# Graph attention block on 8 cores: other load order and first tiles in the opening, scores of the next graph one unit sooner, a square root in the tail

## The chip, the cores and the metric

One Trainium2 chip (trn2), eight cores, each with its own eight of the 64 graphs; the cores exchange nothing. The metric is the device time in microseconds of the slowest core. The profile is taken on that core. Engine names: PE is TensorE (PEld its weight loads), DVE is VectorE, ACT is ScalarE, POOL is GpSimd, SP is SyncE, which issues the DMAs.

## The reference

For each graph x of 128 rows and 512 columns, with an adjacency matrix of 128 x 128:

```
h   = relu(layernorm(x))                       # no gain, no bias
e   = attention(q(h), k(h), v(h), adj^T)       # 8 heads of 64, masked softmax
e   = layernorm(e + h) * g1 + b1
n   = attention(q2(h), ek(e), ev(e), adj)
n   = layernorm(h + n) * g2 + b2
out = x + layernorm(n + W2 gelu(W1 n)) * g3 + b3   # 512 -> 2048 -> 512
```

All in float32. q, k, v, q2, ek, ev are linear layers of 512 x 512 with a bias.

## The kernel before, in words

**Tiling.** A core works on two groups of four graphs (GB = 4), 512 rows at a time. A product of such precision is made of three TensorE products: each operand is split into a high half (rounded to the reduced float type) and a low half (the rest), and hi x hi, hi x lo and lo x hi are added in PSUM. A *tile* is one 128 x 512 result: four pieces k of the contraction with three matmuls each, so twelve matmuls; a *half* (`half_tile`, L974) is six of them. Tiles are `("v", b)`, `("q", m)` and so on. The high halves of weights are made by ScalarE for all but w_v (`HI_BY`, L57), whose quarters VectorE and GpSimd make; the low halves by VectorE but for two of w_q, which GpSimd makes (`LO_BY`, L59).

**The order of the work** is written out by hand: `attention_steps(g)` (L90) and `ffn_steps` (L261) make one list of steps, and each engine walks through the same list and takes its own part of each step. So the order in the list is the order in each engine's queue, and an instruction that waits holds back all that stand behind it on that engine. Semaphores tie the engines together.

**The opening** (ahead of the list). SP issues the loads of x blocks 0 to 3, then the four quarters of w_v, then w_q, small rows, w_k, masks, and w_q2 once the low halves of w_v are done (the two share a buffer). Per x block: VectorE takes the statistics, GpSimd makes the factors in three small operations (`norm_factors`, L591), ScalarE applies the norm with the relu, TensorE transposes, ScalarE writes the high half and VectorE the low half (`turn_lo`). TensorE fills its time with `WARM_UPS` and `WARM_BETWEEN` matmuls on the identity (L1021 to L1026). Then come the nine `FIRST_TILES` (L75): v of block 0, four of q, four of k.

**The attention runs.** There are four: group 0 and group 1, two layers each. I call them runs 0, 1, 2 and 3. A run has eight units v = 0 to 7: unit v is graph v // 2 with four heads, the even heads for even v and the odd heads for odd v. The stages of a unit: *scores* on TensorE (one step makes both units of a graph, each parity in its own PSUM bank, the order of the eight head products given by `SCORE_ORDER`, L82); *shift* on VectorE (mask and row maximum in four instructions, then a subtraction); *exp* on ScalarE; *pt*, four transposes on TensorE, copied out of PSUM by ScalarE; *av*, the values, on TensorE; *norm* on VectorE (reciprocal and product), and an addition of h on GpSimd. In step v the list holds scores (even v alone), shift and exp of unit v, and pt, av and norm of unit v - 1. Between pt and av TensorE gets *fillers*: halves of tiles that are needed later, as many as `L0_HALVES` (L83) or `L1_HALVES` say. In run 0 the fillers are three v tiles and four of q2 (`L0_TILES`, L73); two halves of them are left for the *bridge* between the layers, where the eight ek and ev tiles are made while the last graph's rows are normed and turned.

The scores step (L1040 to L1045) waits with `if j == 0: wait(pe, s_masked, unit - 1 + par)`: the bank of a parity may be overwritten only when the former unit of that parity has been masked.

**The end.** After the feed-forward part the last four contraction pieces of group 1 are added block by block (`late_down`). Per block VectorE adds the residual, takes statistics and moments, GpSimd makes the reciprocal of the standard deviation by a power (L650 to L661), VectorE centres; for blocks 0 and 1 (`SHARED_OUTS`, L65) ScalarE scales and GpSimd adds x, for blocks 2 and 3 VectorE does both (L957). SP stores each block.

Of the kernel before, what the change touches and what calls it, by code (L numbers as in the profile page):

```python
# [30 lines left out]
P = 128  # L31
# [27 lines left out]
LO_BY = {"pool": [(1, 2), (1, 3)]}  # L59
# [5 lines left out]
SHARED_OUTS = tuple((GROUPS - 1, b) for b in range(GB - 2))  # L65
# [6 lines left out]
FIRST_SPLITS = {1: 2, 4: 3, 6: 4, 7: 5}  # L72
L0_TILES = (("v", 1), ("q2", 0), ("v", 2), ("q2", 1), ("v", 3), ("q2", 2), ("q2", 3))  # L73
BRIDGE_TILES = (("ev", 0), ("ev", 1), ("ev", 2), ("ek", 0), ("ek", 1), ("ek", 2), ("ek", 3), ("ev", 3))
FIRST_TILES = (("v", 0),) + tuple(("q", m) for m in range(KT)) + tuple(("k", m) for m in range(KT))  # L75
TILES = ([(w, 0, m) for w, m in FIRST_TILES]
         + [(w, 0, m) for w, m in L0_TILES + BRIDGE_TILES] + [(w, 1, m) for w, m in FIRST_TILES]
         + [(w, 1, m) for w, m in L0_TILES + BRIDGE_TILES]
# [3 lines left out]
SCORE_ORDER = ((0, 0), (1, 0), (0, 1), (2, 0), (1, 1), (3, 0), (2, 1), (3, 1))  # L82
L0_HALVES = (2, 1, 2, 1, 2, 1, 2, 1)  # L83
# [6 lines left out]
def attention_steps(g):  # L90
# [38 lines left out]
    for u in range(UNITS):  # L129
# [3 lines left out]
        if u == 0:  # L133
            tiles(L0_TILES)
# [5 lines left out]
        if v % 2 == 0:  # L140
            out.append(("scores", unit))
# [27 lines left out]
        half(L0_HALVES[v] if layer == 0 else 2 if last else L1_HALVES[v])  # L169
# [91 lines left out]
def ffn_steps():  # L261
# [72 lines left out]
def build(nc, x, adj_by_layer, w, cols, bias_rows, n2, w1, w2, ffn_cols, ffn_rows, out):  # L334
# [10 lines left out]
    with ctx:  # L345
# [16 lines left out]
        neg_half = sb("neg_half", [P, 1])  # L362
# [73 lines left out]


        s_const, s_ident0, s_ident, s_ones = sem("s_const"), sem("s_ident0"), sem("s_ident"), sem("s_ones")
        s_bias_ev = sem("s_bias_ev")
# [61 lines left out]
        def _(sp):  # L501

            for b in range(GB):
                dst, landed = (x_row, s_xin) if b < 2 else (h_row, s_xfirst)
                sp.dma_start(dst[b % 2][:, :], x_v[0, b]).then_inc(landed[b % 2], 16)
            for i, kind in enumerate(W_ORDER):
# [4 lines left out]
                if i == 0:  # L511
                    for k in range(KT):
                        sp.dma_start(stage_of[kind][:, k, :], pieces[:, k, :]).then_inc(s_first[k], 16)  # L513
                else:
# [69 lines left out]
        def _(pool):  # L584
            nc.gpsimd.memset(ident[:, :], 0.0).then_inc(s_ident0, 1)
            nc.gpsimd.memset(neg_half[:, :], -0.5).then_inc(s_ident0, 1)
            pool.wait_ge(s_ident0, 2)
# [30 lines left out]
            for step in steps:  # L618
# [31 lines left out]
                elif step[0] == "moments":  # L650
# [4 lines left out]
                    if (g, b - 2) in SHARED_OUTS:  # L655
                        pool.wait_ge(s_scaled, b - 1)
                    else:
                        wait_alone(pool, s_out, n - 1)
# [11 lines left out]
        def _(act):  # L670
# [33 lines left out]
            def evac(n):  # L704
# [11 lines left out]
                nc.scalar.activation(dst, ps_tile[n % 2][:, :], ACT.Identity, bias=bias).then_inc(s_evac[n % 2], 1)  # L716
# [14 lines left out]
            for n in range(len(FIRST_TILES)):  # L731
# [5 lines left out]
            for step in steps:  # L737
# [48 lines left out]

                elif step[0] == "out" and step[1:] in SHARED_OUTS:
# [7 lines left out]
        def _(dve):  # L795
# [36 lines left out]
            def evac(n):  # L832
# [7 lines left out]
                nc.vector.tensor_tensor(dst, ps_tile[n % 2][:, :].rearrange("p (h d) -> p h d", h=H),  # L840
# [10 lines left out]
            for b in range(GB):  # L851
# [316 lines left out]
```

## Time and profile before

| what | before |
|---|---|
| median of 3 runs | 407.97 us (407.29 to 409.8) |
| the profiled execution | 407.63 us |
| its span on the slowest core, core 0 | 405.9 us (403.9 to 405.9 over the cores) |
| TensorE busy | 391.9 us, 97% |
| VectorE busy | 234.2 us, 58% |
| ScalarE busy | 172.7 us, 43% |
| GpSimd busy | 105.4 us, 26% |
| mean granted TensorE clock | 0.997 on core 0 |
| chain that ended last, by engine | PE 85%, DMA 4%, POOL 3%, DVE 3%, ACT 2% |

How to read it: the span runs from the first to the last instruction of a core. Busy time of TensorE is rounded up by the profile, since matmuls overlap and their ends are modelled; where a stretch shows less than its full length, the engine stood idle. Times on the axis are microseconds from the start of the span.

### The profile page before, as it was taken

The numbers are of one execution on the slowest core, as the hardware profiler recorded it, in microseconds if no ns is written. First come the engines' busy times: TensorE is split into PE (matmuls) and PEld (weight loads), VectorE is DVE, ScalarE is ACT, GpSimd is POOL, SyncE is SP. The second block draws the span as 40 slices with busy tenths as digits, with TensorE's granted clock in tenths as the row PEclk, the third lists the DMA queues.
The fourth block names the chain that finished last, engine by engine and source line by source line (L and its number), as shares of the span: only waits on it lengthen the run. The fifth ranks groups of instructions, "written<-read, shape, count | busy, mean of one in ns | idle before, by whom it ended". The sixth has DMA issues, their size and how long they took to land.

```text
span 405.9 us, 6058 instructions; the slowest of 8 cores (403.9 to 405.9 us)
## 1 busy us (share of the span) xinstructions
PE 391.9 (97%) x2132; PEld 329.1 (81%) x2132; DVE 234.2 (58%) x621; ACT 172.7 (43%) x306; POOL 105.4 (26%) x157
## 2 busy tenths in 40 slices
PE   8799999999999999999999999999999999999993
PEld 8588888878888888887888888788888888888882
DVE  4626767561455478965457765763892766322166
ACT  3548456635244557766635676532420111111110
POOL 4400043221023122221002322001980128900016
PEclk9999999999999999999999999999999999999998
DMA  7996001130003143462113423323300014100002
GB/s 197 249 250 237 2 27 28 30 101 0 2 26 98 58 105 105 84 181 51 53 52 78 112 74 78 106 76 130 105 0 0 27 52 94 38 0 2 0 0 103
DMA packets 18317, 30.55 MB, mean 75 GB/s; under 512 B 2032, under 2 KB 4080, under 8 KB 18288
## 3 DMA queue, kind: packets, MB, share of 16 engines
q1 hardware_dynamic: 18288, 30.18, 26.7%
q8 instruction: 17, 0.28, 0.3%
q14 instruction: 12, 0.10, 0.1%
HBM read 27.03 MB, written 3.15 MB: 74 GB/s over the span
## 4 chain that ended last, share of the span: by engine, by line
PE 85%; DMA 4%; POOL 3%; DVE 3%; ACT 2%; issue 1%; SPq 1%; POOLq 0%; DVEq 0%
PE bank L1002 50%; PE bank L1011 19%; PE bank L1068 6%; PE bank L1046 4%; PE bank L1055 4%; DMA proj_ek<-in_w_q 3%; PE bank L971 2%; DMA x_row<-in_ffn_w 1%; ACT row L757 1%; POOL w_q_lo L607 1%; POOL row L667 1%; POOL ln_row L596 1%; POOL var_out L659 0%; SPq L513 0%; ACT w_q_hi L702 0%
## 5 line engine op out<-in xcount | busy, mean ns | idle before, releaser
L633 POOL TENSOR_TENSOR row<-row,h_row 128x256 f32<-128x256 f32 x32 | 24.0, 749 | 135.1 <-DVE row L902 135.1
L784 ACT ACTIVATE proj_k<-bank,bias_up 128x512 f32<-128x512 f32 x24 | 16.6, 690 | 79.7 <-PE bank L1002 79.7
L1002 PE MATMUL bank<-hT_hi,w_q_hi 128*128 128x512 f32 x96 | 39.6, 413 | 1.8 <-DVE w_q_lo L823 1.5
L1002 PE MATMUL bank<-hT_hi,w_q_lo 128*128 128x512 f32 x96 | 37.7, 393 | 0.0
L1002 PE MATMUL bank<-hT_lo,w_q_hi 128*128 128x512 f32 x96 | 37.4, 390 | 0.0
L927 DVE CAST act_hi<-proj_k 128x512 fp32r<-128x512 f32 x24 | 15.0, 624 | 36.5 <-PE bank L1011 36.0
L740 ACT ACTIVATE probT<-bank 128x512 f32<-128x512 f32 x32 | 19.1, 597 | 31.5 <-PE bank L1055 31.2
L884 DVE CUSTOM_DVE_ANT_0 prob<-bank,mask 128x128 f32<-128x128 f32 x128 | 29.4, 286 | 4.3 <-PE bank L1046 4.3
L751 ACT ACTIVATE prob<-prob 128x512 f32<-128x512 f32 x32 | 20.0, 625 | 23.1 <-DVE prob L888 23.1
L896 DVE RECIPROCAL recip<-bank 128x4 f32<-128x4 f32 x32 | 5.6, 176 | 36.1 <-PE bank L1068 35.9
L888 DVE TENSOR_TENSOR prob<-prob,peak 128x512 f32<-128x512 f32 x32 | 23.6, 738 | 1.1
L659 POOL TENSOR_SCALAR var_out<-mv_out 128x1 f32<-128x1 f32 x8 | 5.1, 638 | 69.3 <-DVE mv_out L947 69.3
L1002 PEld LDWEIGHTS bank<-hT_hi,w_q_hi 128*128 128x128 f32 x96 | 18.1, 188 | 6.1 <-issue 1.9
L929 DVE TENSOR_TENSOR act_lo<-proj_k,act_hi 128x512 fp32r<-128x512 f32 x24 | 22.4, 935 | 0.8
L1002 PEld LDWEIGHTS bank<-hT_hi,w_q_lo 128*128 128x128 f32 x96 | 18.0, 188 | 4.1
L1055 PE MATMUL bank<-ident,prob 128*128 128x128 f32 x128 | 20.1, 280 | 0.9 <-ACT prob L751 0.9
L1002 PEld LDWEIGHTS bank<-hT_lo,w_q_hi 128*128 128x128 f32 x96 | 18.1, 189 | 3.1
L1002 PE MATMUL bank<-hT_hi,w_k_hi 128*128 128x512 f32 x48 | 19.4, 403 | 0.0
L1002 PE MATMUL bank<-hT_hi,w_k_lo 128*128 128x512 f32 x48 | 18.9, 393 | 0.0
L1002 PE MATMUL bank<-hT_lo,w_k_hi 128*128 128x512 f32 x48 | 18.7, 390 | 0.0
L1068 PEld LDWEIGHTS bank<-val_ev,probT 128*128 128x128 f32 x128 | 16.8, 191 | 1.3
L1068 PEld LDWEIGHTS bank<-val_v,probT 128*128 128x128 f32 x128 | 16.8, 191 | 1.3
(192 smaller groups left out, 1047.8 us busy)
## 6 DMA issues: line engine op xcount, KB each, us to landing
x_row<-in_ffn_w SPq DMA_DIRECT2D x32, 256.0 KB, 2.9
h_row<-in_x SPq DMA_DIRECT2D x18, 256.0 KB, 2.8
val_v<-in_x SPq DMA_DIRECT2D x8, 256.0 KB, 3.4
x_row<-in_x SPq DMA_DIRECT2D x6, 256.0 KB, 3.6
proj_q<-in_w_v SPq DMA_DIRECT2D x4, 256.0 KB, 6.8
proj_ek<-in_w_q SPq DMA_DIRECT2D x1, 1024.0 KB, 11.7
val_ev<-in_w_k SPq DMA_DIRECT2D x1, 1024.0 KB, 16.6
proj_q<-in_w_q SPq DMA_DIRECT2D x1, 1024.0 KB, 17.1
```

Of the source, the lines that this page charges most:

```text
L633: nc.gpsimd.tensor_tensor(dst, dst, parity_heads(h_row[b % 2][:, :], par), ALU.add).then_inc(s_add, 1)
L740: nc.scalar.activation(probT[:, :], ps_probT[:, :], ACT.Copy).then_inc(s_pt_evac, 1)
L751: nc.scalar.activation(prob[unit % 2][:, :], prob[unit % 2][:, :], ACT.Exp, scale=SCALE).then_inc(s_exp, 1)
L784: nc.scalar.activation(act_f(f), ps_tile[n % 2][:, :], ACT.Gelu, bias=bias_up[:, t:t + 1]).then_inc(s_gelu, 1)
L884: masked = nc.vector.tensor_tensor_reduce(dst[:, j, :], src[:, j, :], mask[layer][:, v // 2, :], 1.0, LOWEST, ALU.add, ALU.max, peak[:, un ...
L888: nc.vector.tensor_tensor(dst, dst, peak[:, unit % 2, :].unsqueeze(2).broadcast_to([P, HU, P]), ALU.subtract).then_inc(s_shift, 1)
L929: nc.vector.tensor_tensor(lo, act_f(f), hi.bitcast(F32), ALU.subtract).then_inc(s_act, 1)
L1002: last = nc.tensor.matmul(ps_tile[n % 2][:, :], lhsT, rhs, start=(k == 0 and i == 0), stop=(k == KT - 1 and i == 2))
L1011: mm = nc.tensor.matmul(ps_down[b][:, :], a[:, b * P:(b + 1) * P], c[t], start=(start and i == 0), stop=(stop and i == 2))
L1046: mm = nc.tensor.matmul(ps_scores[par][:, j * P:(j + 1) * P], q[half, j, b * P:(b + 1) * P], k[half, j, b * P:(b + 1) * P], start=True, st ...
L1055: last = nc.tensor.transpose(ps_probT[:, j * P:(j + 1) * P], prob[unit % 2][:, j * P:(j + 1) * P], ident[:, :])
L1068: last = nc.tensor.matmul(ps_av[par][:, j * HV:(j + 1) * HV], probT[:, j * P:(j + 1) * P], (val_ev if layer else val_v)[:, b, 2 * j + par, ...
```

## The change

It has five parts.

1. SP loads x blocks and w_v quarters in turn: x0, x1, w0, x2, w1, x3, w2, w3, in place of all x and then all of w_v. VectorE's splits of w_v stand between the statistics of the x blocks, and ScalarE takes a turned block's high half ahead of the next block's relu. GpSimd makes the low half of w_v's last quarter too.
2. Three v tiles of group 0 (`OPEN_V = 3`) are made ahead of the q and k tiles, in units of three matmuls (`open_unit`) whose order mixes with the last two turns. The third uses a bank of `ps_av`. Run 0's fillers are then one v tile and four q2 tiles, ten halves; `L0_HALVES[0]` hands out eight of them in the units, 2, 0, 1, 1, 1, 1, 1, 1, and two are kept for the bridge.
3. `SCORE_ORDER` alternates the parities strictly. The scores of units v = 2, 4, 6 move from the head of their own step into the step before, behind its pt and ahead of its fillers.
4. exp of units v > 0 comes directly behind the copy of the transposes, ahead of the two other ScalarE steps (apply, h_again).
5. In the tail of group 1, ScalarE takes a square root (bias eps) and VectorE a reciprocal, in place of GpSimd's power; blocks 0, 1 and 2 are finished by ScalarE and GpSimd, block 3 by VectorE.

```diff
-LO_BY = {"pool": [(1, 2), (1, 3)]}
+LO_BY = {"pool": [(0, 3), (1, 2), (1, 3)]}
...
-SHARED_OUTS = tuple((GROUPS - 1, b) for b in range(GB - 2))
+SHARED_OUTS = tuple((GROUPS - 1, b) for b in range(GB - 1))
...
-FIRST_SPLITS = {1: 2, 4: 3, 6: 4, 7: 5}
-L0_TILES = (("v", 1), ("q2", 0), ("v", 2), ("q2", 1), ("v", 3), ("q2", 2), ("q2", 3))
+OPEN_V = 3
+FIRST_SPLITS = {OPEN_V: 2, OPEN_V + 3: 3, OPEN_V + 5: 4, OPEN_V + 6: 5}
+L0_TILES = ((("q2", 0), ("v", 3), ("q2", 1), ("q2", 2), ("q2", 3)),
+            (("v", 1), ("q2", 0), ("v", 2), ("q2", 1), ("v", 3), ("q2", 2), ("q2", 3)))
...
+FIRST_LOADS = (("x", 0), ("x", 1), ("w", 0), ("x", 2), ("w", 1), ("x", 3), ("w", 2), ("w", 3))
+OPEN_UNITS = ((0, 0), (0, 1), ("turn", 2), (1, 0), (1, 1), ("turn", 3), (0, 2), (1, 2), (0, 3), (1, 3),
+              ) + tuple((b, k) for b in range(2, OPEN_V) for k in range(KT))
...
-SCORE_ORDER = ((0, 0), (1, 0), (0, 1), (2, 0), (1, 1), (3, 0), (2, 1), (3, 1))
-L0_HALVES = (2, 1, 2, 1, 2, 1, 2, 1)
+SCORE_ORDER = tuple((j, par) for j in range(HU) for par in range(2))
+L0_HALVES = ((2, 0, 1, 1, 1, 1, 1, 1), (2, 1, 2, 1, 2, 1, 2, 1))
...
-        if v % 2 == 0:
+        if v == 0:
             out.append(("scores", unit))
         out.append(("shift", unit))
...
             finish(unit - 1)
+        if v:
+            out.append(("exp", unit))
         if v % 2 == 0:
             if v >= 4:
                 out.append(("apply", run, v // 2 - 2))
...
             out.append(("h_again", run, v // 2))
+        if v == 0:
+            out.append(("exp", unit))
         if first and u in (5, 7):
             out.append(("relu_x", (u - 5) // 2))
-        out.append(("exp", unit))
...
-        half(L0_HALVES[v] if layer == 0 else 2 if last else L1_HALVES[v])
+        if v in (1, 3, 5):
+            out.append(("scores", unit + 1))
+        half(L0_HALVES[g][v] if layer == 0 else 2 if last else L1_HALVES[v])
...
     for b in range(GB):
-        out.extend([("late_down", b), ("add_res", 1, b), ("stats", 1, b), ("moments", 1, b)])
-        if b:
-            out.append(("out", 1, b - 1))
-        out.append(("centre", 1, b))
-    out.append(("out", 1, GB - 1))
+        out.extend([("late_down", b), ("add_res", 1, b), ("stats", 1, b), ("moments", 1, b), ("centre", 1, b),
+                    ("invert", 1, b), ("out", 1, b)])
...
-            for b in range(GB):
+            relu_x(0, 0)
+            for b in range(1, GB):
+                turn_hi("h", 0, b - 1)
                 relu_x(b, b, x_row if b < 2 else h_row)
-                if b:
-                    turn_hi("h", 0, b - 1)
...
+                elif step[0] == "moments" and step[1] == 1:
+
+                    n = GB + step[2]
+                    act.wait_ge(s_mv_out, n + 1)
+                    if step[2] == 0:
+                        act.wait_ge(s_ident, 1)
+                    act.wait_ge(s_rstd_out, n - 1)
+                    nc.scalar.activation(std_out[:, n % 2:n % 2 + 1], mv_out[:, n % 2, 1:2], ACT.Sqrt,
+                                         bias=eps[:, :]).then_inc(s_std_out, 1)
...
-            for b in range(GB):
-                ln_x(b, b, s_xin if b < 2 else s_xfirst, 16, x_row if b < 2 else h_row)
+            ln_x(0, 0, s_xin, 16)
+            ln_x(1, 1, s_xin, 16)
             split_first(0)
+            turn_lo("h", 0, 0)
+            ln_x(2, 2, s_xfirst, 16, h_row)
             split_first(1)
-            turn_lo("h", 0, 0)
+            turn_lo("h", 0, 1)
+            ln_x(3, 3, s_xfirst, 16, h_row)
             split_first(2)
-            turn_lo("h", 0, 1)
             turn_lo("h", 0, 2)
-            split_first(3)
             turn_lo("h", 0, 3)
...
+                elif step[0] == "invert":
+
+                    g, b = step[1:]
+                    dve.wait_ge(s_std_out, b + 1)
+                    if b >= 2:
+                        dve.wait_ge(s_scaled, b - 1)
+                    nc.vector.reciprocal(rstd_out[:, b % 2:b % 2 + 1], std_out[:, b % 2:b % 2 + 1]).then_inc(s_rstd_out, 1)
...
+            def open_unit(b, k):
+
+                pe.wait_ge(s_turn_lo[("h", 0)], b + 1)
+                wait_lo(pe, 0, k)
+                for i, (a, c) in enumerate(((0, 0), (0, 1), (1, 0))):
+                    last = nc.tensor.matmul(tile_bank(b)[:, :], hT[a][:, k, b * P:(b + 1) * P], (w_hi, w_lo)[c]["v"][:, k, :],
+                                            start=(k == 0 and i == 0), stop=(k == KT - 1 and i == 2))
+                if k == KT - 1:
+                    last.then_inc(s_tile, 1)
...
+            for b in range(2):
                 pe.wait_ge(s_relu, b + 1)
-                turn(("h", 0), b, (x_row if b < 2 else h_row)[b % 2])
-                if b < GB - 1:
-                    warm(WARM_BETWEEN)
-            for n in range(len(FIRST_TILES)):
+                turn(("h", 0), b, x_row[b])
+                warm(WARM_BETWEEN)
+            for b, k in OPEN_UNITS:
+                if b == "turn":
+                    pe.wait_ge(s_relu, k + 1)
+                    turn(("h", 0), k, h_row[k % 2])
+                else:
+                    open_unit(b, k)
+            for n in range(OPEN_V, len(OPEN_TILES)):
                 half_tile(n, 0)
                 half_tile(n, 1)
```

## Rows read from the trace of the kernel before

**Rows 1.** The page's first part: busy time, share of the span, instructions of each engine.
```profile
PE 391.9 (97%) x2132; PEld 329.1 (81%) x2132; DVE 234.2 (58%) x621; ACT 172.7 (43%) x306; POOL 105.4 (26%) x157
```

**Rows 2.** Windows: start:end, length, busy by engine (count), clock, DMA share, GB/s.
```profile
10.00:20.00 10.00, 7.44 (x40) 5.55 (x38) 6.89 (x12) 5.42 (x10) 4.81 (x6) 1.00 0.99 253
...
147.00:178.00 31.00, 31.00 (x216) 27.10 (x216) 26.97 (x100) 22.31 (x41) 9.98 (x20) 1.00 0.46 114
```

**Rows 3.** Waits of TensorE: who waits for whom, total us, times, longest.
```profile
PE bank L1002 <- DVE w_q_lo L823: 1.5, 1, 1.5
...
PE bank L1055 <- ACT prob L751: 0.9, 2, 0.6
```

**Rows 4.** Timeline of VectorE in run 0: start, us, instruction, [idle before <- releaser].
```profile
53.21 0.18 DVE L896 RECIPROCAL recip<-bank 128x4 f32<-128x4 f32 x1 [1.75 <-PE bank L1068]
...
54.61 0.08 DVE L884 DVE_READ_ACCUMULATOR2_ANT peak<- 128x1 f32 x1
54.73 0.69 DVE L888 TENSOR_TENSOR prob<-prob,peak 128x512 f32<-128x512 f32 x1
```

**Rows 5.** Timeline of TensorE at the same place.
```profile
53.01 0.61 PE L1055 MATMUL bank<-ident,prob 128*128 128x128 f32 x4
53.37 0.47 PE L1002 MATMUL bank<-w_v_hi,hT_hi 128*128 128x512 f32 x1
```

**Rows 6.** The chain of waits in run 0: start, us, piece (scores, two halves, values).
```profile
47.80 1.19 PE bank L1046 x16
...
49.58 2.76 PE bank L1002 x12
52.33 0.84 PE bank L1068 x8
```

**Rows 7.** The page's costliest groups: the exponential; busy us, mean ns, idle before.
```profile
L751 ACT ACTIVATE prob<-prob 128x512 f32<-128x512 f32 x32 | 20.0, 625 | 23.1 <-DVE prob L888 23.1
```

**Rows 8.** Timeline of TensorE: the last wait of the opening.
```profile
20.63 0.50 PE L1002 MATMUL bank<-hT_hi,w_q_hi 128*128 128x512 f32 x1 [0.28 <-POOL w_q_lo L607]
```

**Rows 9.** Timeline of ScalarE, VectorE and GpSimd in the opening.
```profile
5.91 0.81 ACT L673 ACTIVATE x_row<-x_row,ln_next 128x512 f32<-128x512 f32 x1 [3.90 <-POOL ln_next L598]
...
8.09 0.60 ACT L683 ACTIVATE hT_hi<-bank 128x512 fp32r<-128x512 f32 x1
...
7.78 0.66 DVE L797 BATCH_NORM_STATS2 st_x<-h_row 128x6 f32<-128x512 f32 x1
...
9.75 0.43 DVE L829 CAST w_v_hi<-proj_q 128x512 fp32r<-128x512 f32 x1
10.21 0.69 DVE L823 TENSOR_TENSOR w_v_lo<-proj_q,w_v_hi 128x512 fp32r<-128x512 f32 x1
...
9.98 0.28 POOL L594 TENSOR_SCALAR var_x<-mv_x 128x1 f32<-128x1 f32 x1
...
11.51 0.47 POOL L598 TENSOR_SCALAR ln_next<-mv_x,ln_next 128x1 f32<-128x1 f32 x1 [0.17 <-POOL ln_next L596]
11.92 1.12 POOL L614 CAST w_v_hi<-proj_q 128x512 fp32r<-128x512 f32 x1
```

**Rows 10.** Timeline of GpSimd: its two low halves of w_q.
```profile
17.98 2.60 POOL L607 TENSOR_TENSOR w_q_lo<-proj_ek,w_q_hi 128x512 fp32r<-128x512 f32 x2 [4.93 <-ACT w_q_hi L702]
```

**Rows 11.** Timeline of VectorE in the tail.
```profile
393.42 0.69 DVE L934 TENSOR_TENSOR row<-bank,row 128x512 f32<-128x512 f32 x1
...
396.14 0.69 DVE L934 TENSOR_TENSOR row<-bank,row 128x512 f32<-128x512 f32 x1
...
400.48 0.18 DVE L947 BATCH_NORM_AGGREGATE mv_out<-st_out 128x2 f32<-128x6 f32 x1 [0.20 <-DVE st_out L940]
...
402.55 0.75 DVE L963 SCALAR_TENSOR_TENSOR row<-row,rstd_out,val_v 128x512 f32<-128x512 f32 x1 [0.52 <-DVE row L955]
```

**Rows 12.** Timeline of ScalarE: its two table loads.
```profile
0.72 1.28 ACT L673 ACT_TABLE_LOAD   x1 [0.72 <-PEq L1158]
244.94 1.28 ACT L780 ACT_TABLE_LOAD   x1
```

More of the change, by code:

```diff
@@ L133, in attention_steps @@
         if u == 0:
-            tiles(L0_TILES)
+            tiles(L0_TILES[g])
         if u == LAYER_UNITS:
@@ L361, in build @@
         val_v = sb("val_v", [P, GB, H, HV])
-        neg_half = sb("neg_half", [P, 1])
+        neg_half, eps, std_out = sb("neg_half", [P, 1]), sb("eps", [P, 1]), sb("std_out", [P, 2])
         col, ffn_col, bias_up = sb("col", [P, 6, KT]), sb("ffn_col", [P, 2, KT]), sb("bias_up", [P, FT])
@@ L435, in build, with tile_bank @@
         ps_down = ps_scores + ps_av
+        def tile_bank(n):
+            return ps_av[n - 2] if 2 <= n < OPEN_V else ps_tile[n % 2]
         s_const, s_ident0, s_ident, s_ones = sem("s_const"), sem("s_ident0"), sem("s_ident"), sem("s_ones")
-        s_bias_ev = sem("s_bias_ev")
+        s_bias_ev, s_std_out = sem("s_bias_ev"), sem("s_std_out")
         s_first = [sem(f"s_first{k}") for k in range(KT)]
@@ L501, in _ @@
         def _(sp):
-            for b in range(GB):
-                dst, landed = (x_row, s_xin) if b < 2 else (h_row, s_xfirst)
-                sp.dma_start(dst[b % 2][:, :], x_v[0, b]).then_inc(landed[b % 2], 16)
+            first_pieces = w["v"].rearrange("(k p) n -> p k n", p=P)
+            for what, i in FIRST_LOADS:
+                if what == "x":
+                    dst, landed = (x_row, s_xin) if i < 2 else (h_row, s_xfirst)
+                    sp.dma_start(dst[i % 2][:, :], x_v[0, i]).then_inc(landed[i % 2], 16)
+                else:
+                    sp.dma_start(stage_of["v"][:, i, :], first_pieces[:, i, :]).then_inc(s_first[i], 16)
             for i, kind in enumerate(W_ORDER):
@@ L510, in _ @@
                 pieces = w[kind].rearrange("(k p) n -> p k n", p=P)
[L511 to L514, printed above, removed]
+                if i > 0:
                     sp.dma_start(stage_of[kind], pieces).then_inc(s_stage[i % 3], 16)
@@ L586, in _ @@
             nc.gpsimd.memset(neg_half[:, :], -0.5).then_inc(s_ident0, 1)
-            pool.wait_ge(s_ident0, 2)
+            nc.gpsimd.memset(eps[:, :], LN_EPS).then_inc(s_ident0, 1)
+            pool.wait_ge(s_ident0, 3)
             nc.gpsimd.affine_select(out=ident[:, :], in_=ident[:, :], compare_op=ALU.not_equal, fill=1.0,
@@ L649, in _ @@
                     nc.gpsimd.tensor_tensor(x_res[b], x_res[b], shift3[:, :], ALU.add).then_inc(s_xb, 1)
-                elif step[0] == "moments":
+                elif step[0] == "moments" and step[1] == 0:
                     g, b = step[1:]
@@ L654, in _ @@
                     wait(pool, s_rstd_out, n)
[L655 to L658, printed above, removed]
+                    wait_alone(pool, s_out, n - 1)
                     nc.gpsimd.tensor_scalar(var_out[:, :], mv_out[:, b % 2, 1:2], LN_EPS, None, ALU.add).then_inc(s_var_out, 1)
@@ L730, in _ @@
             act.wait_ge(s_const, 32)
-            for n in range(len(FIRST_TILES)):
+            for n in range(len(OPEN_TILES)):
                 evac(n)
@@ L839, in evac @@
                 dst = (val_v if kind == "v" else val_ev)[:, b, :, 0:HD]
-                nc.vector.tensor_tensor(dst, ps_tile[n % 2][:, :].rearrange("p (h d) -> p h d", h=H),
+                nc.vector.tensor_tensor(dst, tile_bank(n)[:, :].rearrange("p (h d) -> p h d", h=H),
                                         bias_row[kind][:, :].rearrange("p (h d) -> p h d", h=H),
@@ L850, in _ @@
             nc.vector.memset(val_v[:, :, :, HD:HV], 1.0).then_inc(s_ones, 1)
-            for b in range(GB):
-                ln_x(b, b, s_xin if b < 2 else s_xfirst, 16, x_row if b < 2 else h_row)
+            ln_x(0, 0, s_xin, 16)
+            ln_x(1, 1, s_xin, 16)
             split_first(0)
+            turn_lo("h", 0, 0)
+            ln_x(2, 2, s_xfirst, 16, h_row)
             split_first(1)
-            turn_lo("h", 0, 0)
+            turn_lo("h", 0, 1)
+            ln_x(3, 3, s_xfirst, 16, h_row)
             split_first(2)
-            turn_lo("h", 0, 1)
             turn_lo("h", 0, 2)
-            split_first(3)
             turn_lo("h", 0, 3)
-            for i, k in LO_BY["dve"][KT:]:
+            for i, k in LO_BY["dve"][KT - 1:]:
                 split_lo(i, k)
@@ L864, in _ @@
                     dve.wait_ge(s_const, 32)
-                    evac(TILE_NO[("v", 0, 0)])
+                    for b in range(OPEN_V):
+                        evac(TILE_NO[("v", 0, b)])
                 elif (i, k) == (3, 3):
@@ L1021, in _ @@
             warm(WARM_UPS)
-            for b in range(GB):
+            for b in range(2):
                 pe.wait_ge(s_relu, b + 1)
-                turn(("h", 0), b, (x_row if b < 2 else h_row)[b % 2])
-                if b < GB - 1:
-                    warm(WARM_BETWEEN)
-            for n in range(len(FIRST_TILES)):
+                turn(("h", 0), b, x_row[b])
[4 more added lines that the diff above has]
+                    turn(("h", 0), k, h_row[k % 2])
+                else:
+                    open_unit(b, k)
+            for n in range(OPEN_V, len(OPEN_TILES)):
                 half_tile(n, 0)
```

9 lines of the change are left out of this document (5 added, 4 removed).

## Prediction

> **What bounds the kernel now.** I read the busy shares first. TensorE is busy for 391.9 of 405.9 us [rows 1]. Cut by stretches, it has no idle time in the 31 us of group 1's first attention run, where VectorE is busy for 27 of them, and 2.56 us of idle time in the ten microseconds around the first tiles [rows 2]. TensorE's waits come next: after the opening it waits twice for an exponential, 0.9 us together, and inside the opening 1.5 us for the first low half of w_q [rows 3]. So two things are worth money: idle time of TensorE before about 21 us, and the tail behind its last matmul. In between, whatever makes TensorE wait lengthens the run, and whatever relieves another engine gives back 0.9 us at most from these waits.
>
> The sum is made against the profiled execution, 407.63 us for a span of 405.9; the median of the three runs is 407.97, 0.34 us above it.
>
> **The attention runs: a new wait.** There are four runs of eight units. In the old order TensorE does in an even unit v: scores of v and v+1, transposes of unit v-1, filler halves, values of v-1. The change takes the scores of the next pair out of the head of the even unit and puts them into the odd unit before it, behind the transposes and ahead of filler and values. Their second matmul now belongs to the odd parity, and it overwrites the bank that the masking of the current odd unit still has to read: it waits for that masking. On VectorE the masking of unit v stands behind the normalisation of v-2, and this waits for the values of v-2, the very thing that TensorE finished last in the unit before. Only the transposes lie between.
>
> In rows: the values of unit 1 end, VectorE starts its reciprocal at 53.21, and the last mask instruction of unit 3 is over at 54.61 + 0.08 = 54.69 [rows 4]. TensorE issues the transposes at 53.01 and is free for something else at 53.37 [rows 5]. Sixteen score instructions take 1.19 us [rows 6], so the two that need not wait take 0.15 and TensorE stands from 53.52 until about 54.72, with 0.03 for the semaphore: **1.2 us**. What hides this today is the filler half issued at 53.37; it is now queued behind the waiting scores, and the values behind it. The wait arises at v = 3 and 5 of all four runs, and at v = 1 of group 1's first run, where the unit before also ends with values: nine places. At v = 1 of the other runs nothing is normalised in unit 0, so I cost it at nothing; later weight splits on VectorE could make up to 0.4 us of one of them.
>
> Run 0 loses more, because its fillers shrink from twelve halves to eight. An even unit with one half is 0.36 of transposes (53.01 to 53.37), 1.38 of matmuls (half of 2.76) and 0.84 of values, 2.6 us [rows 5, 6]. From the end of the values VectorE and ScalarE need 1.52 to the last mask, 0.04 and 0.69 for the subtraction and 0.63 for the exponential, some 2.9, and a semaphore each [rows 4, 7]: the transposes of the next unit come 0.3 to 0.6 late, I take 0.45. I count this at three places (units 3, 5 and 7). Run 0: 2 x 1.2 + 3 x 0.45 = 3.75 us. Runs 1, 2, 3: (2 + 3 + 2) x 1.2 = 8.4. **+12.15 us**. The bounds: 9 x 1.1 = 9.9 when run 0 finds cover, and 13.2 with one microsecond of further lateness. The new order of the pairs alternates the two row halves of the array strictly; the trace has no strictly alternating sequence, and if it saves 0.1 of each 1.19 it gives 1.6 us, if nothing, nothing. I take nothing, since the old sequence alternates in most places, and keep 1.6 for the range.
>
> **The exponential sooner.** It passes two ScalarE instructions (apply and h_again). The price is that these wait behind the VectorE subtraction; their readers, the turn and the addition on GpSimd, come a unit or more later. The gain is the two waits of run 3: **-0.9** [rows 3].
>
> **The opening.** Before, 21 matmuls of 512 columns (tile v0's twelve and nine of the first q tile) have been issued when TensorE goes over to running without a gap at 20.63 [rows 8]. At 2.76 / 12 = 0.23 each [rows 6] they are 4.8 us of work, so the steady work began, in effect, at 15.8. After, three v tiles are 36 matmuls, 8.3 us, and the question is when these end. The same eight 256 KB loads are issued ahead of w_q in either order, so w_q lands as before. The path: the first turned block's high half is moved at 8.09 to 8.69, now ahead of the second block's 0.81 of relu [rows 9], so the second turn slips to about 9.5 and the units of tile 0 start at 10.8, behind the warm-up matmuls. VectorE then does, from 8.7 on, low half (0.69 too), third block's statistics (0.66 and 0.18, some 0.9 with the semaphore), w_v split (0.43 and 0.69), low half, fourth block's statistics [rows 9]: these end near 13.0. GpSimd's three operations on it took 9.98 to 11.98 [rows 9]: 14.9; relu 15.75; turn 16.2. Then two units of 0.69 (three matmuls); the last quarter of w_v, now split wholly by GpSimd, is ready at 14.9 + 1.12 + 1.3 = 17.3 [rows 9, 10], in time; six more units end at 21.7. Effective start 21.7 - 8.3 = 13.4: **-2.4 us**. Bounds: without any wait behind 10.8 the 36 matmuls and two turns of 0.4 end at 19.9, a gain of 4.2; if x blocks and GpSimd are later by 2.4, nothing. The q tiles then need w_q's low halves from GpSimd, 2.60 for two, begun when the third high half is there [rows 10]; they are done by 21.6 and TensorE asks for the last at 23.7: hidden. The load of w_q2 is issued by SP after GpSimd's split, near 17.3, where it used to follow VectorE's at about 14.6; the DMA engines are full all the while (share 0.99 [rows 2]) with w_q, w_k and masks that were issued before it, so it costs nothing; with that cover gone it would be 2.7 us on a tile wanted after 40 us. The two v tiles' evacuations move on VectorE to where it waits for w_k. The eps memset delays the identity by about 0.1 us, inside the rounding.
>
> The four halves fewer in run 0 are the same matmuls done earlier: zero. The bridge gets its two halves as before.
>
> **The tail.** For group 1 the power on GpSimd becomes a square root on ScalarE and a reciprocal on VectorE (0.18 like the one at 53.21 [rows 4]), and block 2's output leaves VectorE. VectorE's cycle per block, 396.14 - 393.42 = 2.72, is paced by TensorE; with the reciprocal it is 2.84, so block 3 starts 0.35 later. Behind the last moments (400.48 + 0.18) come centring 0.75, reciprocal 0.18, output 0.75 and four semaphores, without block 2's output (0.75) and without the 0.52 of waiting for GpSimd [rows 11]: the last output ends near 402.8 instead of 403.3. **-0.5**, bounds -0.9 (no slip) and +0.3 (below).
>
> The square root needs another table. At the start a table load ran at 0.72 while the ScalarE instruction that it serves began at 5.91; a load took 1.28 us [rows 9, 12]. I therefore let it run unseen behind the last gelu. If it ran only once the moments are there, the reciprocal of block 0 would come 0.8 late, on a VectorE cycle without slack: +0.3 in place of -0.5. The Trainium skill, "ScalarE: Activation LUTs", section "What ACT_TABLE_LOAD costs", counts a drain of about 1380 ns on top of 1283 for every switch of sets. By it the sum would be some 1.4 us higher if nothing covered the switch; the trace agrees with the load itself, 1.28 us [rows 12].
>
> **Sum**: 407.63 + 12.15 - 0.9 - 2.4 - 0.5 = **416.0 us**, 2.0% slower.
>
> **The rivals.**
> A, faster: the waits are hidden because the attention runs are paced by VectorE (27 of 31 us [rows 2]), so that holding TensorE back only uses time that it would have lost later. Price: 407.63 - 2.4 - 0.9 - 0.5 = 403.8. It decides at whether TensorE has idle time at these units now; it has none [rows 2, 3]. Chance 0.09.
> B, about the same: the waits are nine and no more (9.9), the pairs save 1.6, and the opening 3.5, the tail 0.5: 411.0. For it: the pipeline may settle differently; against it: every term at its good end. 0.11.
> C, TensorE's clock falls in the waits. It was granted at 1.00, 2.4 GHz, in the stretch with 2.56 us of idle time [rows 2]. Were it at 1.2 GHz for the scores, filler and values behind each of nine waits, some 4 us [rows 6], these would take twice as long: 416 + 36 = 452. The Trainium skill, "TensorE: Matmul & The Clock Gate", section "A second HAM failure mode: psum-queue depth-cycling", reports just that for frequent short pauses between matmul groups. The trace speaks against it; 0.03.
> D, the opening doesn't do what it says: the fourth block comes so late by VectorE and GpSimd that the three tiles end at 24, and nothing is gained: 418.4. 0.12.
>
> **How the numbers follow.** My own case has 0.65. A measurement of this kernel can tell about 1% from no change, so "same" is 403.9 to 412.05. Slower: 0.65 + 0.12 + 0.03 = 0.80; same 0.11; faster 0.09. The range leaves out A, C and part of B: 410.3 (+9.9 - 0.9 - 4.2 - 0.5 - 1.6) to 420 (13.2 of waits, an opening of 0, +0.3 in the tail, about 420).
>
> **What would show it.** Right: TensorE's waits name the mask instruction as releaser, nine times near 1.2 us, longest in run 0; the steady work starts with 36 v matmuls done near 21.7; no wait for an exponential in run 3; the table load before the first moments. Wrong: no wait of TensorE for masks; a bridge that starts earlier than before; a clock under 0.99.

## The result, and the profile after

The changed kernel takes 417.75 us (median of four runs, 417.45 to 418.05); the kernel before, run beside it, 408.88. The ratio is 1.0233, interval [1.021, 1.0257]: slower. The profiled execution took 417.67, its span is 415.6 on the slowest core, core 4. The forecast was 416.0 with a range of 410.3 to 420. Some executions of the experiments below were slow, with a lower clock on one die or both; the medians and ratios given are those of the others.

First the page's busy part, and the stretch of group 1's first attention run (columns as in [rows 1, 2]):

```profile
PE 396.5 (95%) x2124; PEld 327.5 (79%) x2124; DVE 233.8 (56%) x623; ACT 175.3 (42%) x312; POOL 103.6 (25%) x152
```

```profile
147.00:178.00 31.00, 28.86 (x199) 24.83 (x198) 22.63 (x87) 18.90 (x35) 7.55 (x15) 1.00 0.36 94
```

The same work, but TensorE now has 2.14 us of idle time in a stretch where it had none [rows 2], and VectorE, at 22.6 us in place of 27.1, does less in it. The clock is 1.00. TensorE's waits name the cause (who waits for whom, total us, times, longest):

```profile
PE bank L1090 <- DVE peak L906: 6.0, 9, 0.7
...
PE bank L1041 <- DVE w_v_lo L843: 0.9, 1, 0.9
...
PE bank L1099 <- ACT prob L762: 0.6, 2, 0.3
PE bank L1112 <- ACT probT L751: 0.2, 1, 0.2
```

L1090 is the score product, L906 the mask instruction: nine waits, in the nine places forecast. The 0.7 us of one is less than it costs, since ends of matmuls are modelled; starts tell more. (A head product is two instructions in the trace, so the eight products of a graph are sixteen.) In run 0, unit 3, on TensorE:

```profile
53.73 0.66 PE L1099 MATMUL bank<-ident,prob 128*128 128x128 f32 x4 [0.31 <-ACT prob L762]
54.32 0.48 PE L1090 MATMUL bank<-proj_k,proj_q 64*128 64x128 f32 x2
55.32 1.16 PE L1090 MATMUL bank<-proj_k,proj_q 64*128 64x128 f32 x14 [0.52 <-DVE peak L906]
56.41 0.50 PE L1031 MATMUL bank<-w_v_hi,hT_hi 128*128 128x512 f32 x1
```

and on VectorE at the same place:

```profile
53.82 0.15 DVE L918 RECIPROCAL recip<-bank 128x4 f32<-128x4 f32 x1
...
55.18 0.08 DVE L906 DVE_READ_ACCUMULATOR2_ANT peak<- 128x1 f32 x1
55.30 0.69 DVE L910 TENSOR_TENSOR prob<-prob,peak 128x512 f32<-128x512 f32 x1
```

The first score product, two instructions, goes at 54.32; the second starts at 55.32, 0.06 after the last mask instruction ends (55.18 + 0.08). The fillers that stood at this place start at 56.41: 2.09 after the first product, where the sixteen instructions take 1.09 without a wait (experiment 8). So this wait costs 1.00. The chain on VectorE, from reciprocal to last mask, takes 1.44 (1.48 in [rows 4]).

A tenth, smaller wait doesn't show in this view. At unit 1 of run 3 two weight splits stand ahead of the mask on VectorE, it ends at 214.90, and the scores take 1.56 to the next start in place of 1.09: 0.47. The forecast costed this place at nothing and said that it could be up to 0.4.

**Where the time went.** I cut every core's span at the first score product of each run, at the last values of run 3 and at TensorE's last matmul; the numbers are means over the eight cores, and "before" is the mean of its two profiled executions (its own and the one run again below).

| us | before | after | difference | forecast |
|---|---|---|---|---|
| start to first scores, plus run 0 | 100.98 | 102.25 | +1.27 | +1.35 |
| run 1 | 39.25 | 41.30 | +2.05 | +2.4 |
| run 2 and bridges | 62.70 | 65.99 | +3.29 | +3.6 |
| run 3 | 41.41 | 42.95 | +1.54 | +1.5 |
| feed-forward, to the last matmul | 152.91 | 156.08 | **+3.17** | 0 |
| behind the last matmul | 7.45 | 6.56 | -0.89 | -0.5 |
| span | 404.70 | 415.14 | +10.4 | +8.35 |

The attention rows came out close to the forecast. The feed-forward row didn't: nothing there was to change. TensorE's one wait in it, 0.7 us for act_lo at its start, stands in the kernel before too (0.8). From the first to the last of 404 matmuls of 512 columns in an unbroken row (start, us, instruction), after:

```profile
306.19 0.40 PE L1050 MATMUL bank<-w_end_lo,act_hi 128*128 128x512 f32 x1
...
399.82 0.40 PE L1050 MATMUL bank<-w_end_hi,hT_lo 128*128 128x512 f32 x1
```

and before:

```profile
298.01 0.39 PE L1011 MATMUL bank<-w_end_lo,act_hi 128*128 128x512 f32 x1
...
389.38 0.39 PE L1011 MATMUL bank<-w_end_hi,hT_lo 128*128 128x512 f32 x1
```

These are 403 steps: 93.63 us against 91.37, or 232.3 ns a matmul against 226.7. The clock is fully granted in both, and the matmuls before 40 us start 226.7 ns apart in both.

### The profile page after: what moved, and what is told of

The parts are those of the page before. It is cut to its first block and busy times, and to the rows that moved or that the text cites. A ratio compares the mean times of both kernels' runs of the same rounds, so it can differ in the third digit from the quotient of the medians.

```text
span 415.6 us, 6053 instructions; the slowest of 8 cores (414.5 to 415.6 us)
## 1 busy us (share of the span) xinstructions
PE 396.5 (95%) x2124; PEld 327.5 (79%) x2124; DVE 233.8 (56%) x623; ACT 175.3 (42%) x312; POOL 103.6 (25%) x152
## 5 line engine op out<-in xcount | busy, mean ns | idle before, releaser
L647 POOL TENSOR_TENSOR row<-row,h_row 128x256 f32<-128x256 f32 x32 | 24.9, 779 | 142.1 <-DVE row L924 142.1
L949 DVE CAST act_hi<-proj_k 128x512 fp32r<-128x512 f32 x24 | 16.7, 696 | 37.7 <-PE bank L1050 37.2
L906 DVE CUSTOM_DVE_ANT_0 prob<-bank,mask 128x128 f32<-128x128 f32 x128 | 29.4, 285 | 1.2 <-PE bank L1090 1.2
L910 DVE TENSOR_TENSOR prob<-prob,peak 128x512 f32<-128x512 f32 x32 | 22.2, 692 | 1.1
L727 ACT ACTIVATE proj_q<-bank,col 128x512 f32<-128x512 f32 x16 | 10.9, 683 | 13.8 <-PE bank L1031 13.8
## 6 DMA issues: line engine op xcount, KB each, us to landing
proj_ek<-in_w_q SPq DMA_DIRECT2D x1, 1024.0 KB, 10.8
```

The costliest lines, as they stand in the source:

```text
L647: nc.gpsimd.tensor_tensor(dst, dst, parity_heads(h_row[b % 2][:, :], par), ALU.add).then_inc(s_add, 1)
L727: nc.scalar.activation(dst, tile_bank(n)[:, :], ACT.Identity, bias=bias).then_inc(s_evac[n % 2], 1)
L906: masked = nc.vector.tensor_tensor_reduce(dst[:, j, :], src[:, j, :], mask[layer][:, v // 2, :], 1.0, LOWEST, ALU.add, ALU.max, peak[:, un ...
L910: nc.vector.tensor_tensor(dst, dst, peak[:, unit % 2, :].unsqueeze(2).broadcast_to([P, HU, P]), ALU.subtract).then_inc(s_shift, 1)
L949: nc.vector.tensor_copy(hi, act_f(f)).then_inc(s_act_hi, 1)
```

## The experiments

**1. The kernel again**, as a yardstick.

> The kernel before, unchanged, to read its spacing of matmuls once more. In the first profile of the changed kernel the 512-column matmuls of the feed-forward part stand 233 ns apart on all cores, in the profile of the kernel before 226.7 ns; over some 590 matmuls from 255 us on that is about 3 us that the prediction did not have. Theory P (the pace belongs to the execution or the chip, not to the change): here the spacing may be 233 ns too, and the time near 410 us. Theory Q (a part of the change sets the pace): 226.7 ns here again, about 407.5 us.

Measured: 408.4, ratio 1.0004 [0.9985, 1.0022]. The feed-forward part takes 152.90 again, in the mean of the cores, so the longer one came with the change.

**2. The moved scores alone, in the kernel before.** Theory W: fillers queued behind scores that wait for the mask. Rival A: the runs are paced by VectorE and the waits are free.

```diff
-        if v % 2 == 0:
+        if v == 0:
             out.append(("scores", unit))
...
+        if v in (1, 3, 5):
+            out.append(("scores", unit + 1))
         half(L0_HALVES[v] ...)
```
(and the new `SCORE_ORDER`)

> The kernel before with one part of the change alone: the scores of the next graph in the odd unit, ahead of the fillers, and the strictly alternating order of the pairs. Theory W (TensorE waits there for the masking of the odd unit): nine waits of 1.0 to 1.2 us that name the mask instruction, 9 to 11 us more, ratio 1.022 to 1.027. Rival A (the runs are paced by VectorE and the waits cost nothing): within 0.5% of before. If theory Q holds and the pace comes with this part, 233 ns in the feed-forward part and 3 us more.

Measured: 419.04, ratio 1.0264 [1.0247, 1.0282], +10.8 us: more than the whole change. Rival A falls. The feed-forward part keeps its 152.9, so what lengthens it is in another part of the change. TensorE's waits here:

```profile
PE bank L1048 <- DVE peak L886: 7.2, 10, 0.8
```

Ten, not nine: with the old run 0, unit 1 waits as well.

**3. The change with the scores put back** in the head of the even unit, in the old order.

> The changed kernel with the scores back at the head of the even unit and the old order of the pairs; all else as changed. Theory W: no wait of TensorE for masks; opening -2.1, tail -0.9, exponential some tenths, against 0 to 2 us that run 0 loses with eight fillers in place of twelve: 1 to 4 us under before, ratio 0.990 to 0.998. Rival (the thin fillers of run 0 and the opening are what costs, the scores are free): ratio 1.015 or more, as after.

Measured: 409.03, ratio 1.0028 [1.0015, 1.0041]. I had expected it below the kernel before. Its feed-forward part takes 156.09 us, as in the changed kernel, although no wait for a mask is left; so what lengthens it came with one of the parts that are still in: opening, exponential or tail.

**4. The opening alone** (loads in turn, three v tiles first, the new run 0 fillers).

> The kernel before with the new loads, the three v tiles first and the eight fillers of run 0 alone; scores, exponential and tail as before. Theory W: the steady work starts some 2 us earlier; run 0 with thin fillers gives 0 to 2 us of it back: ratio 0.995 to 1.001. Rival D (the opening gains nothing): 1.000 to 1.005, with the first scores 5.4 us later than before (24 matmuls more in front of them) in place of 3.3.

Measured: 407.79, ratio 0.9987 [0.9976, 0.9998]. The first scores come 3.67 us later with 24 more matmuls ahead, which are 24 x 0.2267 = 5.44: the opening gains 1.8. Run 0 takes 58.06, and without those matmuls it should take 61.26 - 5.44 = 55.82: 2.2 are given back. TensorE's waits for an exponential (prob) and for the copied transposes (probT) show where:

```profile
49.68 1.11 PE L1096 MATMUL bank<-val_v,probT 128*128 128x65 f32 x8 [0.83 <-ACT probT L751]
...
61.86 0.66 PE L1083 MATMUL bank<-ident,prob 128*128 128x128 f32 x4 [0.38 <-ACT prob L762]
...
69.58 0.66 PE L1083 MATMUL bank<-ident,prob 128*128 128x128 f32 x4 [0.38 <-ACT prob L762]
...
237.34 0.66 PE L1083 MATMUL bank<-ident,prob 128*128 128x128 f32 x4 [0.73 <-ACT prob L762]
```

Three of them are in run 0; the one at 237.34 is run 3's, which the kernel before has too. The two at 61.86 and 69.58 follow units with one filler half: from the values to the next transposes 1.38 pass, against 0.84 without a wait, so each costs 0.54. The one at 49.68 is in unit 1, which has no filler at all: from its transposes to its values 1.43 pass, against 0.36 for the transposes alone, so it costs 1.07. Together 2.15, what run 0 gives back; the thin fillers of the prediction are half of it. The profiled spans agree with no gain (405.1 in the mean of the cores, 404.7 before); the 0.4 by which the median fell is less than single executions differ by.

**5. Two unused buffers alone.** In experiment 3 the tail had come with two new buffers, `eps` and `std_out`, allocated among the small ones; with them everything behind moves by 64 or 128 bytes in each partition. Theory M: the places of the buffers set the spacing. Rival K: the code does.

```diff
-        neg_half = sb("neg_half", [P, 1])
+        neg_half, eps, std_out = sb("neg_half", [P, 1]), sb("eps", [P, 1]), sb("std_out", [P, 2])
```

> The kernel before with two unused small buffers (eps and std_out, 64 bytes of each partition) added at the place where the change has them, and nothing else; every buffer allocated later moves by 64 or 128 bytes. Theory M (the 512-column matmuls of the feed-forward part start 231 to 233 ns apart in the changed kernel, against 226.7 before, because the buffers of activations and their neighbours have moved by 128 bytes): spacing 231 to 233 ns, about 585 matmuls x 5 ns = 2 to 3 us longer, ratio to before 1.005 to 1.008. Theory K (the spacing comes with the code: other instructions in the tail, the exponential sooner): spacing 226.7, ratio 0.998 to 1.002.

Measured: 411.05, ratio 1.005 [1.0029, 1.0071]; feed-forward 156.08 us, on every core between 156.04 and 156.12. Not one instruction differs from the kernel before. Rival K falls. (The ratio makes 2.0 us of it, the stage 3.2; in experiment 12, where the stage loses the same, the ratio makes 3.4.)

**6. The changed kernel with both buffers in a gap**, so that all others lie where they lay.

```diff
-        neg_half, eps, std_out = ...
+        neg_half = sb("neg_half", [P, 1])
...
         var_out, rstd_out = sb("var_out", [P, 1]), sb("rstd_out", [P, 2])
+        eps_std = sb("eps_std", [P, 3])
+        eps, std_out = eps_std[:, 0:1], eps_std[:, 1:3]
```

> The changed kernel, with eps and std_out in one buffer that fits into a gap, so that every other buffer lies where it lay before. Theory M: spacing 226.7 in the feed-forward part, 2 to 3 us faster than the changed kernel, 414.5 to 416, ratio 1.016 to 1.019. Theory K: 417.5, ratio 1.023, spacing 231 to 233.

Measured: 416.61 (415.0 to 418.01), ratio 1.0181 [1.0139, 1.0224]. The same 404 matmuls on core 0 take 91.37 us again: theory M holds. In the profiled executions of this and the next two kernels some cores were granted less of the 2.4 GHz clock near the end (core 2 of the next one 0.95 on average between 340 and 400 us, core 0 1.00), and the feed-forward part of these cores is 0.7 to 2.1 us longer; cores 0 and 1 have 152.9 in all three.

**7. The same, with the scores put back.**

> The changed kernel with the scores back at the head of the even unit, in the old order, and eps and std_out placed as in the run above: opening, sooner exponential and tail without the moved buffers. Theory M: the gains of the three parts show, opening -0.5 (as measured alone), exponential -0.9, tail -0.9: 405.5 to 406.8, ratio 0.994 to 0.997. Theory K: as measured with the moved buffers, 409, ratio 1.003.

Measured: 407.78, ratio 0.9954 [0.9932, 0.9976]. So opening, exponential and tail together do gain, about 1.9 us by the ratio and 1.3 by the stages, once the buffers lie as before; and the moved scores are 416.61 - 407.78 = 8.8 us, by runs (mean of the cores) +1.51, +2.12, +2.74 and +2.47.

**8. The moved scores behind the fillers.** The same kernel as 6, but in the odd unit transposes, fillers, scores, values.

```diff
-        if v in (1, 3, 5):
-            out.append(("scores", unit + 1))
         half(L0_HALVES[g][v] if layer == 0 else 2 if last else L1_HALVES[v])
+        if v in (1, 3, 5):
+            out.append(("scores", unit + 1))
```

> The changed kernel, eps and std_out placed as above, with the moved scores behind the fillers of the odd unit instead of ahead of them: transposes, fillers, scores, values. Theory W (what costs is that the fillers are queued behind scores that wait for the mask): the fillers of 1.38 or 2.76 us cover the 1.2 us, the nine waits go, and the time is within 0 to 3 us of the run with the scores back: 405.5 to 409, ratio 0.994 to 1.003. Rival S (scores one unit sooner cost in any place, since the values and so VectorE's normalisation come later by the 1.2 us of the scores): at least half of the loss stays, 411 to 415, ratio 1.008 to 1.018.

Measured: 406.01, ratio 0.9929 [0.9905, 0.9954]. All nine waits for masks are gone, and this is the fastest kernel of the study. Run 2 on TensorE, where one unit had lost 1.2 us in experiment 6:

```profile
152.83 0.60 PE L1101 MATMUL bank<-ident,prob 128*128 128x128 f32 x4
153.19 0.47 PE L1033 MATMUL bank<-w_v_hi,hT_hi 128*128 128x512 f32 x1
...
154.75 1.16 PE L1092 MATMUL bank<-proj_k,proj_q 64*128 64x128 f32 x16
155.84 1.11 PE L1114 MATMUL bank<-val_v,probT 128*128 128x65 f32 x8
```

The products run as one piece, 154.75 to 155.84. In experiment 6 the same place reads:

```profile
157.92 0.61 PE L1101 MATMUL bank<-ident,prob 128*128 128x128 f32 x4
158.46 0.48 PE L1092 MATMUL bank<-proj_k,proj_q 64*128 64x128 f32 x2
159.66 1.16 PE L1092 MATMUL bank<-proj_k,proj_q 64*128 64x128 f32 x14 [0.72 <-DVE peak L908]
160.74 0.53 PE L1033 MATMUL bank<-w_v_hi,hT_hi 128*128 128x512 f32 x1
```

Start to next start 2.28 us against 1.09: the wait is 1.19. The same scores, in the same unit but behind its fillers, cost 10.6 us less (416.61 - 406.01; the runs, in the mean of the cores, sum to the same 10.6): it is the place ahead of the fillers that costs, and rival S, that scores cost in any earlier place, falls. The 1.8 by which this kernel is ahead of experiment 7 needs no earlier scores to explain it; the new order of the pairs, which experiment 7 lacks, is worth as much by the next experiment. So the earlier scores gain nothing that can be told even in this place.

**9. The order of the pairs alone**, in the kernel before.

```diff
-SCORE_ORDER = ((0, 0), (1, 0), (0, 1), (2, 0), (1, 1), (3, 0), (2, 1), (3, 1))
+SCORE_ORDER = tuple((j, par) for j in range(HU) for par in range(2))
```

> The kernel before with the new SCORE_ORDER alone: the eight head products of a graph alternate the two parities strictly, in the old place. Theory O (a pair of products of different row halves overlaps, one of equal halves doesn't: the trace of the run with scores behind the fillers has 1.16 us from the first score matmul to the last end, against 1.27 in the old order): sixteen times 0.1, -1.6 us, ratio 0.995 to 0.997. Rival (the saving lies in time that TensorE loses to others anyway, as the prediction took it): 0, ratio 0.999 to 1.001.

Measured: 406.50, ratio 0.9964 [0.9941, 0.9987], -1.5 us. On TensorE:

```profile
101.26 1.16 PE L1046 MATMUL bank<-proj_ek,proj_q 64*128 64x128 f32 x16
102.35 0.50 PE L1002 MATMUL bank<-w_v_hi,hT_hi 128*128 128x512 f32 x1
```

1.09 us where the old order took 1.19 [rows 6]; in the mean of the cores runs 0 to 3 are shorter by 0.59, 0.47, 0.43 and 0.43.

**10. The exponential sooner alone.**

```diff
             finish(unit - 1)
+        if v:
+            out.append(("exp", unit))
...
-        out.append(("exp", unit))
```

> The kernel before with the exponential sooner alone (ahead of apply and h_again). The prediction's step: TensorE's two waits of run 3 for an exponential go, -0.9, ratio 0.997 to 0.9985. Rival (the copy of the transposes is late next, since apply and h_again now stand between the exponential and it): 0 to -0.4, with waits for probT in their place, ratio 0.999 to 1.001.

Measured: 407.80, ratio 0.9995 [0.9977, 1.0013]: no difference that can be told. By stages both theories hold in part: run 3 is 0.93 shorter and its waits for exponentials are gone, but run 2 is 0.58 longer. TensorE and ScalarE in unit 2 of run 2, and TensorE's waits:

```profile
153.92 0.61 PE L1058 MATMUL bank<-ident,prob 128*128 128x128 f32 x4
```

```profile
152.53 0.63 ACT L754 ACTIVATE prob<-prob 128x512 f32<-128x512 f32 x1 [1.41 <-DVE prob L891]
153.07 0.80 ACT L760 ACTIVATE row<-row,ln_row 128x512 f32<-128x512 f32 x1
153.78 0.80 ACT L749 ACTIVATE h_row<-h_row,ln_cur 128x512 f32<-128x512 f32 x1
...
155.57 0.58 ACT L743 ACTIVATE probT<-bank 128x512 f32<-128x512 f32 x1
```

```profile
PE bank L1071 <- ACT probT L743: 0.3, 1, 0.3
```

The same unit in the kernel run again:

```profile
152.88 0.60 PE L1055 MATMUL bank<-ident,prob 128*128 128x128 f32 x4
```

```profile
153.52 0.60 ACT L740 ACTIVATE probT<-bank 128x512 f32<-128x512 f32 x1
```

Apply and h_again (L760, L749), which the exponential now passes, run behind it and hold back the next copy of the transposes (L743): it begins 1.65 after the transposes begin, against 0.64. The values wait for it: they start 1.92 after the first filler, against 1.47.

**11. The tail alone**, both buffers in the gap.

> The kernel before with the new tail alone, eps and std_out placed in the gap so that no other buffer moves. The prediction's step: -0.5, and by the changed kernel's own trace, -0.9 from TensorE's last matmul to the end of the span: ratio 0.9975 to 0.999. Rival (the square root's table load lies on the path without the changed attention runs): +0.3, ratio 1.0005.

Measured: 407.27, ratio 0.9973 [0.9958, 0.9988], -1.1. Behind the last matmul it takes 6.77 us in place of 7.45, a gain of 0.7.

**12. Which buffers.** 64 unused bytes behind the last of the small buffers: these stay, the large ones behind move by 128.

```diff
+        pad = sb("pad", [P, 16])
```

> The kernel before with an unused buffer of 64 bytes behind the last of the small ones: the small buffers stay where they are, and the large ones behind them (activations, the last w2 pieces, the second group's turned rows, which share their place with w_q2's and w_ek's staging) move by 128 bytes as in the changed kernel. Theory M for the large buffers: spacing 231 to 233 ns in the feed-forward part, ratio 1.005 to 1.007. Rival (the small buffers, statistics and biases, do it): 226.7, ratio 0.999 to 1.001.

Measured: 411.67, ratio 1.0083 [1.0054, 1.0113]; 404 matmuls in 93.63 us on the slowest core:

```profile
299.39 0.40 PE L1012 MATMUL bank<-w_end_lo,act_hi 128*128 128x512 f32 x1
...
393.02 0.40 PE L1012 MATMUL bank<-w_end_hi,hT_lo 128*128 128x512 f32 x1
```

It is the large buffers (activations of the feed-forward part, the last w2 pieces, group 1's turned rows). Rival and theory M differ by 3 us here, and M holds. The attention's large buffers move as well, and no run gets longer by it. Which of the buffers it is, and by what mechanism, stays open: nearly every pair of operands is slower, even hT with w_q (229.9 ns against 226.9), which lie where they lay. A move by another distance wasn't tried.

## Why the prediction was right, and where it wasn't

The direction, the mechanism and the time came out: 417.75 in a range of 410.3 to 420. But that the time lies so close to 416.0 is in part luck. The sum lacked 3.2 us of the buffers and took 1.5 of the order of the pairs at nothing, and these cancel in part; and two of its other terms were made up otherwise than it said.

- **The new wait (+12.15).** Right in kind and place: nine waits for the mask, the fillers behind them. A full one measures 1.19 (1.2 forecast); there are seven of these, two of 1.00 in run 0, and the tenth of 0.47: 10.8, against 10.8 for the forecast's nine. By experiments 6 and 7 the moved scores cost 8.8 net of the order's 1.5 to 1.9, so 10.3 to 10.7 without it. "Longest in run 0" was wrong: there TensorE comes late to the scores by the exponential (0.31 at 53.73), and this eats into the wait.
- **Thin fillers (3 x 0.45 = 1.35).** Right in size, and in two of the three places. In the changed kernel the values before the transposes at 53.73 and 61.86 (units 3 and 5) take 1.31 and 1.30 to them, against 0.84: 0.47 and 0.46. No transposes are late in unit 7. In its place unit 6 loses 0.42: its fillers at 67.67 take 1.89 to the values, against 1.47, since the copy of the transposes (68.90) stands on ScalarE behind four evacuations of turned rows (67.51). Together 1.35. What the prediction didn't name is unit 1 without a filler: it costs 1.07 in experiment 4, and only the moved scores, which fill this place in the changed kernel, hide it. So most of the 57.35 - 55.82 = 1.5 that run 0 gives back in experiment 3 isn't the forecast's term.
- **The order of the pairs (0 taken, -1.6 as the bound).** This step failed: the order is worth its bound, -1.5. "The old sequence alternates in most places" was an argument, not a row; 0.1 of 1.19 us was there to be had in each of sixteen score steps.
- **The exponential (-0.9).** Right in run 3 (-0.93), wrong as a sum. I said that apply and h_again are wanted a unit or more later, and left out the copy that is queued behind them: +0.58 in run 2. In run 0 it gains 0.7 where the fillers are thin (58.06 in experiment 4, 57.35 in experiment 3), which I had not seen. In the kernel before, alone, it gains nothing that can be told (experiment 10).
- **The opening (-2.4).** It gains 1.8 by the mean of the cores (experiment 4). On core 4 the 36 v matmuls give way to the first q matmul at 22.05, for 21.7 forecast, with the one wait for w_v's low half (0.9) that the sum had as in time:

```profile
21.83 0.39 PE L1041 MATMUL bank<-w_v_hi,hT_lo 128*128 128x512 f32 x1
22.05 0.39 PE L1031 MATMUL bank<-hT_hi,w_q_hi 128*128 128x512 f32 x1
```

- **The tail (-0.5).** It gains 0.7 (experiment 11) to 0.9, the good end of the bounds. The slip of 0.35 was wrong: with the tail alone VectorE's last block starts at 398.89, against 398.86 before, so the reciprocal's 0.15 finds room in the cycle that TensorE paces. The table load lies where I put it, directly behind the last gelu and four us ahead of the first square root:

```profile
398.15 0.69 ACT L795 ACTIVATE proj_k<-bank,bias_up 128x512 f32<-128x512 f32 x1 [2.11 <-PE bank L1031]
398.86 1.28 ACT L805 ACT_TABLE_LOAD   x1
402.94 0.30 ACT L805 ACTIVATE std_out<-mv_out,eps 128x1 f32<-128x1 f32 x1 [2.80 <-DVE mv_out L969]
```

  By the Trainium skill, "ScalarE: Activation LUTs", section "What ACT_TABLE_LOAD costs", a drain of about 1380 ns would come on top of the load. The trace agrees with the load, 1.28, and not with the drain. Here ScalarE was idle behind the gelu, so a drain could have delayed nothing; but at the first gelu's load the engine is busy on both sides:

```profile
251.56 0.81 ACT L768 ACTIVATE row<-row,ln_row 128x512 f32<-128x512 f32 x1
252.38 1.28 ACT L791 ACT_TABLE_LOAD   x1
253.68 0.63 ACT L791 ACTIVATE proj_k<-proj_k 128x512 f32<-128x512 f32 x1
```

  The load starts 0.01 after the instruction ahead of it ends, and the gelu 0.02 after the load. The kernel before shows the same, with the load's end at 246.22 [rows 12] and the gelu at 246.23. So a change of tables costs 1.28 us here even where nothing covers it.
- **The missing step: two small buffers (+3.17).** I costed the eps memset and not where its buffer lies. Nothing in the trace of before shows its price, but the kernel's source shows the move: `eps` and `std_out` are allocated ahead of the other small and all those large buffers (the edit of experiment 5), and an allocation moves what comes behind it.
- **The rivals.** A (waits cost nothing) fell with experiment 2. B asked for every term at its good end; the pairs and the tail came to it, the waits and the opening didn't. C fell: the granted clock was 0.996 to 0.999 of 2.4 GHz over the cores, in spite of ten waits. The Trainium skill's rule in "TensorE: Matmul & The Clock Gate", section "A second HAM failure mode: psum-queue depth-cycling", would have the clock go up and down with frequent short pauses; this trace shows none of that. D (nothing gained in the opening) holds for the opening alone if run 0's loss is put down to it, by another mechanism than D's.

The terms as the stages measured them add up to the whole: 8.8 (moved scores with their order) + 0.5 (opening with run 0, alone) - 0.9 + 0.6 - 0.7 (exponential, in runs 3, 2 and 0) - 0.8 (tail) + 3.2 (buffers) = 10.7, against 10.4 between the mean spans.

## What to carry to other kernels

A step that is moved ahead in an in-order queue holds back all that stands behind it if its buffer isn't free yet. Ask which instruction frees the buffer, and put the moved step behind the filler that covers that wait; here the same step cost 10.6 us more ahead of the fillers than behind them. When an instruction passes others on an engine, name also who is queued behind those others. And put a new small buffer into a gap, as here, so that no other buffer moves, or measure the kernel with the buffer alone.

## What was not expected of the hardware

- 64 unused bytes ahead of the large buffers, which move them by 128 bytes in each partition, slow the feed-forward part's 512-column matmuls from 226.7 to 232.3 ns, 3.2 us in all, with the clock fully granted and no wait between them in the trace.
- Eight head products of 64 rows that alternate strictly between the two row halves take 1.09 us, and 1.19 in an order with two pairs of neighbours of equal half (two instructions each product).
